# A four-layer block on one core: zero-filled blocks of fixed rows, another order of steps, and 192-channel products cut 128 + 64

## The chip, the cores and the metric

The kernel runs on one core of a Trainium2 chip. The metric is the device time of one execution in microseconds, the median of several runs. The engines are TensorE (PE in the profile, its weight loads PEld), VectorE (DVE), ScalarE (ACT), GpSimd (POOL) and SyncE (SP), which here only issues transfers.

## What is computed

Four images of 16x16 positions with 192 channels pass through four layers: window attention with relative positions and an MLP (L0), a small adapter (L1), full attention and an MLP (L2), and a spectral mixing by Fourier transforms (L3).

```python
# L0: y = layer_norm(x); windows of 14x14 (padded)
attn = softmax((q * scale) @ k.T + rel_h[..., None] + rel_w[:, :, :, None, :])
x = x + window_back(attn @ v @ w_proj + b_proj)
x = x + gelu(layer_norm(x) @ w_fc1 + b_fc1) @ w_fc2 + b_fc2     # 192 -> 768 -> 192
# L1
h = layer_norm(x) @ W1 + b1                                     # 192 -> 12
x = x + (h * sigmoid(1.702 * h)) @ W2 + b2
# L2: 12 heads of 16 over all 256 positions
x = x + softmax(q @ k.T * scale) @ v @ proj_w + proj_b
x = x + gelu(layer_norm(x) @ lin1_w + lin1_b) @ lin2_w + lin2_b
# L3: per block of 24 channels in the spectrum of rfft2
x = x + irfft2(softshrink(relu(X @ w1 + b1) @ w2 + b2))
```

## The kernel before

The four images `a` to `d` each run through the same chain of steps (`CHAIN`): `stats`, `ln`, `qk`, `rel`, `parts`, `v`, `rel_load`, `rel_rows`, `pad`, seven `top` steps, `top_rows`, fourteen `attn` steps, `mix`, `proj`, then `stats`, `ln`, two `fc1`, `fc2`, and the like for the other layers. The string `INTERLEAVE` says in which order: each small letter is the next step of that image, each capital its `sides` step (the loads that spread q and k by side). Every engine and SP's queue walk the same list `ORDER` and do their share of each step, each strictly in that order, waiting on semaphores. So the string fixes what stands ahead of what on every engine.

A product over 192 channels is cut into two halves of 96 rows (`CH`). The activations `xt_all` have 128 rows, of which 32 are zero, so each output block is two full-array matmuls (`kt` 0 and 1). That holds for `qk` (line 654), `v` (667), `fc1` (780) and `hid` (797). Every fp32 matmul stands in the trace as two instructions. The `ln` step transposes the normalised `xhat` in four transposes (643), and ACT copies the result with scale and bias into `xt` (866).

In layer 0's attention each head uses up to 48 rows: 16 of q or k, 28 of relative positions, 3 of masks, 1 of the row maximum. Two sides of the array are used, at row 0 and row 64 (`SIDE`), and the heads are issued so that the sides alternate (lines 588, 602). `top` steps compute logits for the row maximum, which DVE reduces (1086); `attn` S steps compute them again for the exponential on ACT (925), W and P steps treat the small windows and the padding, O steps multiply by v (625), R steps transpose back (754). P's result goes through a small transfer, the pad row (937), which O waits for.

The rows that don't change (masks, one-hot positions) are loaded once for each of three ring buffers (lines 496, 498), from a table of one head that the transfer repeats for six heads. SP issues these twelve at the start, after the images and the first parameters. The parameters come in segments: two for L0 at the first `rel_load`, two for L2 at the second `rel_rows`. After `rel`, the relative terms go to DRAM (887), come back gathered (459), are transposed (687) and go to the ring of q by four transfers for each image (527). The PSUM tile `big` is a ring of three, `one` a ring of two.

Of the kernel before, what the change touches and what calls it, by code (L numbers as in the profile page):

```python
# [40 lines left out]
N = HW * HW  # L41
# [6 lines left out]
CH = C // 2  # L48
F = 4 * C
FM = F // P  # L50
SCALE = HD ** -0.5
# [8 lines left out]
S_ROWS = QK_ROWS + PARTS  # L60
# [12 lines left out]
TOP_AT = MASK_AT + 3  # L73
L_ROWS = TOP_AT + 1
SIDE, NS = 64, NH // 2
# [36 lines left out]
L0_SEGMENTS, L2_SEGMENTS, OVER_REL, OVER_L0 = (2, 3), (4, 5), 6, 7  # L112
# [31 lines left out]
for _l in range(2):  # L144
# [66 lines left out]
def program(nc, x_in, packed, vsmall, consts, rows, table, y_out):  # L211
    ctx = ExitStack()
    with ctx:
# [57 lines left out]
        PLACE_Q, PLACE_G, PLACE_X = QKM * N, NT * NPOS * NH, NT * C + 2 * N  # L271
# [28 lines left out]
        xhat = part(P, at, NT, C)  # L300
        xt = part(CH, at + NT * C, 2, N)
# [17 lines left out]
        q_all, o_all, xt_all = part(P, 0, 2, N), part(P, 0, 2, N), part(P, PLACE_Q + PLACE_G + NT * C, 2, N)  # L319
# [21 lines left out]
        setup_rows = [sem(f"setup_rows{u}") for u in range(B)]  # L341
# [6 lines left out]
        xhat_ready = sem("xhat_ready")  # L348
        qk_step = sem("qk_step")
# [3 lines left out]
        sides_ready = sem("sides_ready")  # L353
# [65 lines left out]
        ln_gb = p_("ln_gb", CH).rearrange("p (i k h) -> p i k h", i=5, k=2)  # L419
# [28 lines left out]

        SIDE_LOADS = 4 * REL_RING
# [18 lines left out]
        def _(sp):  # L468
# [106 lines left out]
        def _(pe):  # L575
# [21 lines left out]
            def queries(out, u, layer, h, tile_):  # L597

                if layer == 1:
                    return mm(out[:, 0:N], qs(u)[0:QK_ROWS, h * N:(h + 1) * N][:, tile_ * P:(tile_ + 1) * P],  # L600
                              ks(u)[0:QK_ROWS, h, :], start=True, stop=True)
# [30 lines left out]

            for stage, k, u, n in ORDER:
                uses = USES.get((stage, k, u, n))
                if stage == "ln":
                    have(pe, "ident")
                    pe.wait_ge(xhat_ready, NTH[stage, k, u] + 1)
# [3 lines left out]
                    for hf in range(2):  # L641
# [770 lines left out]
```

## Time and profile before

| | |
|---|---|
| runs | 335.77, 338.29, 343.24 us, median 338.29 |
| the profiled execution | 338.15 us, its span 336.3 us |
| PE busy | 304.7 us (91%), 2460 matmul instructions |
| DVE, ACT, POOL busy | 180.4, 143.1, 50.5 us |
| mean granted TensorE clock | 0.944 of full speed |
| transferred | 27.27 MB in 19707 packets |

The span is the time from the first to the last instruction of the profiled execution. The rows further down come from views of that one execution. A wait is named after what ended it; the granted clock is a share of 2.4 GHz and takes two levels, 1.00 and 0.50.

### The profile page before, as it was taken

The numbers are of one execution on the slowest core, as the hardware profiler recorded it, in microseconds if no ns is written. First come the engines' busy times: TensorE is split into PE (matmuls) and PEld (weight loads), VectorE is DVE, ScalarE is ACT, GpSimd is POOL, SyncE is SP. The second block draws the span as 40 slices with busy tenths as digits, with TensorE's granted clock in tenths as the row PEclk, the third lists the DMA queues.
The fourth block names the chain that finished last, engine by engine and source line by source line (L and its number), as shares of the span: only waits on it lengthen the run. The fifth ranks groups of instructions, "written<-read, shape, count | busy, mean of one in ns | idle before, by whom it ended". The sixth has DMA issues, their size and how long they took to land.

```text
span 336.3 us, 6367 instructions
## 1 busy us (share of the span) xinstructions
PE 304.7 (91%) x2460; PEld 241.2 (72%) x2460; DVE 180.4 (54%) x439; ACT 143.1 (43%) x257; POOL 50.5 (15%) x107
## 2 busy tenths in 40 slices
PE   0799899799999999998789897889899999999996
PEld 0578577566877888776676775557677896889996
DVE  4703086534268745558278866697754633432033
ACT  2455505022434654555614453524476217551330
POOL 2517451000030102014022201001023001120000
PEclk9999999855599999999999998799799999999999
DMA  7947752930210000003600558230550000000002
GB/s 263 177 136 235 260 160 59 344 99 24 68 43 3 1 2 2 1 2 104 180 3 0 140 142 247 67 87 0 140 146 2 0 4 1 2 2 0 2 15 80
DMA packets 19707, 27.27 MB, mean 81 GB/s; under 512 B 3368, under 2 KB 15896, under 8 KB 19422
## 3 DMA queue, kind: packets, MB, share of 16 engines
q1 hardware_dynamic: 17278, 23.33, 24.2%
q10 hardware_dynamic: 1568, 2.84, 2.4%
q0 software_dynamic: 832, 0.70, 0.8%
q8 instruction: 20, 0.33, 0.4%
q14 instruction: 9, 0.07, 0.1%
HBM read 15.55 MB, written 8.21 MB: 71 GB/s over the span
## 4 chain that ended last, share of the span: by engine, by line
PE 78%; ACT 8%; DMA 7%; issue 3%; DVE 1%; SPq 1%; ACTq 0%; POOL 0%; DVEq 0%; POOLq 0%
PE big L780 12%; PE one L625 7%; PE big L789 7%; PE big L654 7%; PE big L588 6%; PE big L602 4%; PE big L771 4%; PE big L667 3%; PE big L586 3%; DMA area<-area 3%; PE one L643 3%; PE big L600 3%; PE big L848 2%; PE big L687 2%; ACT probs L925 2%
## 5 line engine op out<-in xcount | busy, mean ns | idle before, releaser
L1086 DVE TENSOR_REDUCE top<-big 98x4 f32<-98x784 f32 (+1 forms) x48 | 50.4, 1092 | 22.2 <-PE big L602 12.6
L925 ACT ACTIVATE probs<-big 98x784 f32<-98x784 f32 (+1 forms) x48 | 42.4, 924 | 45.0 <-PE big L588 29.8
L780 PE MATMUL big<-area,par 128*128 128x256 f32 x192 | 43.7, 381 | 0.4 <-ACT area L946 0.3
L780 PEld LDWEIGHTS big<-area,par 128*128 128x128 f32 x192 | 35.7, 190 | 5.8 <-issue 1.2
L1200 POOL TENSOR_TENSOR var<-mv,eps 128x2 f32<-128x2 f32 x20 | 3.9, 195 | 212.9 <-DVE mv L998 212.9
L789 PE MATMUL big<-par,area 128*128 128x192 f32 x192 | 33.2, 329 | 1.5 <-ACT area L946 1.1
L789 PEld LDWEIGHTS big<-par,area 128*128 128x128 f32 x192 | 31.1, 189 | 2.8 <-issue 2.5
L1154 DVE TENSOR_TENSOR x<-big,x 128x384 f32<-128x384 f32 x20 | 11.1, 555 | 36.8 <-PE big L789 22.3
L625 PE MATMUL one<-probs,v 98*32 98x196 f32 (+1 forms) x384 | 26.9, 405 | 2.3 <-DMA area<-area 2.3
L946 ACT ACTIVATE area<-big,par 128x256 f32<-128x256 f32 x48 | 18.7, 479 | 13.1 <-PE big L780 13.0
L654 PE MATMUL big<-area,par 128*128 128x256 f32 x96 | 23.7, 400 | 0.7 <-ACT area L866 0.7
L643 PE MATMUL one<-par,area 128*96 128x128 f32 x80 | 13.1, 291 | 11.8 <-DVE area L1003 8.7
L588 PE MATMUL big<-q_side,k_side 48*98 48x196 f32 x192 | 23.4, 389 | 0.0
L602 PE MATMUL big<-k_side,q_side 47*98 47x196 f32 x192 | 20.2, 348 | 2.2 <-DMA q_side<-rel_turned 2.0
L654 PEld LDWEIGHTS big<-area,par 128*128 128x128 f32 x96 | 18.9, 202 | 4.6 <-issue 1.8
L866 ACT ACTIVATE area<-one,par 96x256 f32<-96x256 f32 x40 | 20.1, 562 | 4.7 <-PE one L643 3.9
L643 PEld LDWEIGHTS one<-par,area 128*96 128x96 f32 x80 | 8.7, 132 | 16.3 <-issue 15.8
L1139 DVE COPY o_raw<-one 128x256 f32<-128x256 f32 x24 | 10.1, 420 | 18.5 <-PE one L629 9.6
L874 ACT ACTIVATE area<-big,qk_bias,par 128x256 f32<-128x256 f32 x24 | 11.8, 562 | 18.8 <-PE big L654 18.8
L602 PEld LDWEIGHTS big<-k_side,q_side 47*98 47x98 f32 x192 | 15.3, 168 | 5.8 <-issue 4.1
L588 PEld LDWEIGHTS big<-q_side,k_side 48*98 48x98 f32 x192 | 17.6, 191 | 2.5 <-issue 1.2
L625 PEld LDWEIGHTS one<-probs,v 98*32 98x32 f32 (+1 forms) x384 | 10.9, 118 | 11.3 <-issue 4.7
(122 smaller groups left out, 465.0 us busy)
## 6 DMA issues: line engine op xcount, KB each, us to landing
rel_scratch<-area ACTq DMA_DIRECT2D x4, 660.0 KB, 4.0
qs<-q_parts SPq DMA_DIRECT2D x4, 576.0 KB, 4.7
ks<-k_main SPq DMA_DIRECT2D x4, 384.0 KB, 5.6
par<-packed SPq DMA_DIRECT2D x1, 1440.0 KB, 6.1
q_side<-rel_turned SPq DMA_DIRECT2D x16, 84.0 KB
par<-packed SPq DMA_DIRECT2D x1, 1154.0 KB, 8.6
k_side<-table SPq DMA_DIRECT2D x6, 192.0 KB
q_parts<-qk_part SPq DMA_DIRECT2D x4, 288.0 KB, 2.8
```

Source lines behind the costliest of these rows:

```text
L588: return mm(out[0:WH, 0:WN], side_of(k_side(u), h, L_ROWS, slice(kt * WH, (kt + 1) * WH)), side_of(q_side(u), h, L_ROWS, slice(0, WN)), st ...
L602: return mm(out[0:WH, 0:WN], side_of(q_side(u), h, TOP_AT, slice(tile_ * WH, (tile_ + 1) * WH)), side_of(k_side(u), h, TOP_AT, slice(0, WN ...
L625: last = mm(out[j * SLOT:(j + 1) * SLOT, 0:cols], v[u][0:rows, kt, g * GH + j, :], probs[ring][0:rows, kt, j, 0:cols], start=kt == 0, stop ...
L643: last = nc.tensor.transpose(out[0:CH, hf * N + t * P:hf * N + (t + 1) * P], xhat[u][:, t, hf * CH:(hf + 1) * CH], ident)
L654: last = mm(out[:, m * N:(m + 1) * N], w_qkv_all[k][:, kt, m * P:(m + 1) * P], xt_all[u][:, kt, :], start=kt == 0, stop=kt == 1)
L771: last = mm(tile(uses[0])[:, t * N:t * N + C], o_all[u][:, kt, t * P:(t + 1) * P], w_proj_all[k][:, kt, :], start=kt == 0, stop=kt == 1)
L780: last = mm(tile(uses[0])[:, m % 4 * N:(m % 4 + 1) * N], w_fc1_all[k][:, kt, m * P:(m + 1) * P], xt_all[u][:, kt, :], start=kt == 0, stop= ...
L789: last = mm(tile(uses[0])[:, t * N:t * N + C], ft[u][:, m, t * P:(t + 1) * P], w_fc2[k][:, m, :], start=m == 0, stop=m == FM - 1)
L866: last = nc.scalar.activation(xt[u][:, hf, :], tile(uses[0])[0:CH, hf * N:(hf + 1) * N], ACT.Identity, bias=ln_gb[:, k, 1, hf:hf + 1], sca ...
L925: nc.scalar.activation(probs[nth % 2][0:rows, kt, :, 0:cols], tile(uses[0])[0:rows, :].rearrange("p (j n) -> p j n", j=GH)[:, :, 0:cols], ...
L946: last = nc.scalar.activation(ft[u][:, m, :], tile(uses[0])[:, m % 4 * N:(m % 4 + 1) * N], ACT.Gelu, bias=b_fc1[:, k, m:m + 1])
L1086: vec.tensor_reduce(into, src, AX.X, ALU.max, negate=True).then_inc(taken[uses[0][0]], 1)
```

## The change

Products over 192 channels are cut into 128 and 64 rows. The weights' last 64 rows are stored twice, in rows 0 to 63 and 64 to 127, and so are the activations: a DVE copy puts channels 128 to 191 of `xhat` a second time behind them, and the transposes give both. In `qk` and `fc1` a new function `by_halves` first issues all 128-row products of a step (heads), then all 64-row products (tails), which take turns between the upper and the lower rows of the array. The third block of `qk` is cut into two of 128 columns. `v` and `hid` use the same cut, without turns: head, tail, head, tail, all tails in the upper rows.

The fixed rows of the rings grow to 48 rows of k and 16 of q for each side, filled up with zeros, and stand in DRAM for all six heads. A head then uses up to 61 rows in layer 0 and 115 instead of 99 in layer 1. Only the first ring is loaded at the start, the others behind the first two `rel_load`. The L0 segments go behind the second and third `rel_rows`, L2's, now three, to the first three `proj` of layer 0, each after a wait of SP for that `proj`. The rows of ones of layer 1 go behind the last `rel_load`. `INTERLEAVE` is another string. The four memsets of `xt_all` are dropped. In the diff, `hid`, the waits for the new semaphores, and the host's packing are left out.

```diff
+TAIL = C - P
+CX = C + TAIL
+HALVES = ((0, TAIL), (TAIL, P))
+FC1_TILES = (((0, 0), (1, 512), (2, 256), (3, 768)), ((4, 0), (5, 512)))
...
-S_ROWS = QK_ROWS + PARTS
+TOP_PARTS_AT = QK_ROWS + 16
+S_ROWS = TOP_PARTS_AT + PARTS
...
-TOP_AT = MASK_AT + 3
+SIDE, NS = 64, NH // 2
+TOP_AT = MASK_AT + 16
...
-    (None, [("w_qkv1", 2 * 3 * C), ("b_proj1", C), ("w_fc1_1", 2 * F)]),
-    (None, [("b_fc2_1", C), ("w_fc2_1", FM * C), ("fw2", FP * 2 * FC), ("fb1", FP), ("fb2", 3 * C)]),
+    (None, [("w_qkv1", 2 * 3 * C), ("b_proj1", C)]),
+    (None, [("w_fc1_1", 2 * F), ("fw2", FP * 2 * FC)]),
+    (None, [("b_fc2_1", C), ("w_fc2_1", FM * C), ("fb1", FP), ("fb2", 3 * C)]),
...
 INTERLEAVE = (
-    "ababaacdcdabAabcdaaabcbdabBacaadaaacabbdaaaaaabbbbbdababaacabaaCcabbabbbbcDaaccdbbbabcccbadbbccabddbcdbb"
-    "dacccccbcddadbbacccccadbcacddacdcdaccabcdbccadbcddcdddbbddaaddbcaaddcbdbccaddcaaacbbacdadbababbaaaadabbd"
-    "bacdadabccbbbdccbccadcabdcbbbadbdaccbccbcbcabbcacabcdddccbdbcddcadbcdcdadddddddaddbcdadbdcdcdbcddcdcdcda"
-    "dbcd"
+    "aaaaAbcbacabdcadbbBbacabcccdaaaaaaabaCbdcaaaaaacbbbbdbbaabaaccbadaacbabbadbbbcaDadcbbbadcbcabddbbabddbcd"
+    "bbacccacbcadbbcdabcdccbccaccdacdddcbaddccbadddcadaabdbcdddcdbccddbcdbabacdaccabdcaaddbbacaaadcbbbaabdaac"
+    "baaddacabbbdacbcaccbccdacbbddbbaccbbccbccbacbbdccacabdddcbcdbcddbdaccddadddddddaddbcdadbddccdbcddcdcdcdb"
+    "dcad"
 )
...
-            for r in range(REL_RING):
+            def fixed_rows(r):
                 for side in range(2):
                     at = side * SIDE
-                    sp.dma_start(k_ring[r][at + REL_AT:at + L_ROWS, :, :], b_over(table[0:L_ROWS - REL_AT, :], NS))\
-                      .then_inc(sides_ready, 16)
-                    sp.dma_start(q_ring[r][at + MASK_AT:at + TOP_AT, :, :], b_over(table[L_ROWS - REL_AT:, :], NS))\
-                      .then_inc(sides_ready, 16)
+                    sp.dma_start(k_ring[r][at + REL_AT:at + SIDE, :, :], table[0:SIDE - REL_AT, :, :])\
+                      .then_inc(sides_ready[r], 16)
+                    sp.dma_start(q_ring[r][at + MASK_AT:at + TOP_AT, :, :], table[SIDE - REL_AT:, :, :])\
+                      .then_inc(sides_ready[r], 16)
+            fixed_rows(0)
             sp.dma_start(con[:, :], consts).then_inc(const_loaded, 16)
-            for r in range(ATT_RING):
-                sp.dma_start(ks_ring[r][QK_ROWS:S_ROWS, :, :].rearrange("p h n -> p (h n)"), rows).then_inc(const_loaded, 16)
...
-                if (stage, NTH.get((stage, k, u))) == ("rel_load", 0):
-                    for segment in L0_SEGMENTS:
-                        load(segment)
-                if (stage, NTH.get((stage, k, u))) == ("rel_rows", 1):
-                    for segment in L2_SEGMENTS:
-                        load(segment)
+                if stage == "rel_rows" and 0 < NTH[stage, k, u] < 3:
+                    load(L0_SEGMENTS[NTH[stage, k, u] - 1])
+                if stage == "rel_load" and NTH[stage, k, u] + 1 < REL_RING:
+                    fixed_rows(NTH[stage, k, u] + 1)
+                if (stage, k) == ("proj", 0) and NTH[stage, k, u] < len(L2_SEGMENTS):
+                    sp.wait_ge(*filled(uses[0]))
+                    load(L2_SEGMENTS[NTH[stage, k, u]])
                 if (stage, k, u, n) == LAST_STEP["rel_load"]:
...
+                    for r in range(ATT_RING):
+                        sp.dma_start(ks_ring[r][QK_ROWS:P, :, :].rearrange("p h n -> p (h n)"), rows).then_inc(tops_ready, 16)
+                        sp.dma_start(qs_ring[r][QK_ROWS:TOP_PARTS_AT, :], rows[0:TOP_PARTS_AT - QK_ROWS, :]).then_inc(tops_ready, 16)
...
+            def by_halves(blocks):
+                for i, (out, lhsT, rhs, _) in enumerate(blocks):
+                    mm(out, lhsT[:, 0, :], rhs[:, 0, :], start=i < 2, stop=False, skip_group_check=True)
+                for out, lhsT, rhs, side in blocks:
+                    rows_ = slice(*HALVES[side])
+                    last = mm(out, lhsT[rows_, 1, :], rhs[rows_, 1, :], start=False, stop=True, skip_group_check=True)
+                return last
...
-                    pe.wait_ge(xhat_ready, NTH[stage, k, u] + 1)
+                    pe.wait_ge(twin_ready, NTH[stage, k, u] + 1)
...
-                    for m in range(QKM):
-                        for kt in range(2):
-                            last = mm(out[:, m * N:(m + 1) * N], w_qkv_all[k][:, kt, m * P:(m + 1) * P],
-                                      xt_all[u][:, kt, :], start=kt == 0, stop=kt == 1)
+                    w = w_qkv_all[k]
+                    blocks = [(out[:, 0:N], w[:, :, 0:P], xt[u], 0), (out[:, 512:512 + N], w[:, :, P:2 * P], xt[u], 1)]
+                    for t in range(NT):
+                        at = t * 512 + N
+                        blocks.append((out[:, at:at + P], w[:, :, 2 * P:3 * P], xt[u][:, :, t * P:(t + 1) * P], t))
+                    last = by_halves(blocks)
...
-                        for kt in range(2):
-                            last = mm(out[0:hi - lo, col:col + C], xt_all[u][:, kt, lo:hi],
-                                      w_qkv_all[k][:, kt, 2 * C:3 * C], start=kt == 0, stop=kt == 1)
+                        for kt, rows_ in enumerate((P, TAIL)):
+                            last = mm(out[0:hi - lo, col:col + C], xt[u][0:rows_, kt, lo:hi],
+                                      w_qkv_all[k][0:rows_, kt, 2 * C:3 * C], start=kt == 0, stop=kt == 1)
...
-                    for m in range(4 * n, min(4 * n + 4, FM)):
-                        for kt in range(2):
-                            last = mm(tile(uses[0])[:, m % 4 * N:(m % 4 + 1) * N], w_fc1_all[k][:, kt, m * P:(m + 1) * P],
-                                      xt_all[u][:, kt, :], start=kt == 0, stop=kt == 1)
+                    last = by_halves([(tile(uses[0])[:, col:col + N], w_fc1_all[k][:, :, m * P:(m + 1) * P], xt[u], i % 2)
+                                      for i, (m, col) in enumerate(FC1_TILES[n])])
...
-                        vec.memset(xt_all[u][CH:P, :, :], 0.0).then_inc(setup_rows[u], 1)
...
                     last.then_inc(xhat_ready, 1)
+                    dve.wait_ge(xhat_ready, NTH[stage, k, u] + 1)
+                    vec.tensor_copy(xhat[u][:, :, C:CX], xhat[u][:, :, P:C]).then_inc(twin_ready, 1)
```

## Rows read from the trace of the kernel before

**Rows 1.** the page: busy us (share of the span) xinstructions of each engine.
```profile
PE 304.7 (91%) x2460; PEld 241.2 (72%) x2460; DVE 180.4 (54%) x439; ACT 143.1 (43%) x257; POOL 50.5 (15%) x107
```

**Rows 2.** the page: chain that ended last, share of the span by engine.
```profile
PE 78%; ACT 8%; DMA 7%; issue 3%; DVE 1%; SPq 1%; ACTq 0%; POOL 0%; DVEq 0%; POOLq 0%
```

**Rows 3.** stretches: length, busy us (xinstructions) of PE PEld DVE ACT POOL, PEclk, DMA, GB/s.
```profile
64.70:92.00 27.30, 26.99 (x209) 18.77 (x211) 10.06 (x35) 8.36 (x13) 0.00 (x0) 0.50 0.29 84
92.00:130.00 38.00, 37.68 (x390) 31.27 (x389) 26.22 (x67) 17.13 (x27) 5.44 (x10) 1.00 0.04 11
130.00:208.00 78.00, 69.24 (x548) 55.20 (x547) 50.67 (x116) 38.36 (x71) 11.71 (x22) 1.00 0.29 79
215.00:238.80 23.80, 19.78 (x168) 13.80 (x170) 20.10 (x41) 11.91 (x19) 1.75 (x3) 1.00 0.20 51
```

**Rows 4.** timeline 45 to 95 us: start us, us, engine, line, [idle before <-releaser].
```profile
57.77 1.01 SPq L471 DMA_DIRECT2D par<-packed  x2
...
59.58 3.84 PE L602 MATMUL big<-k_side,q_side 47*98 47x196 f32 x40 [0.86 <-DMA q_side<-rel_turned]
...
65.01 1.53 PE L625 MATMUL one<-probs,v 98*32 98x196 f32 x16 [1.59 <-DMA area<-area]
```

**Rows 5.** chain in order of time: start us, us, what.
```profile
50.61 1.84 PE big L687 x9
...
59.54 5.43 DMA area<-area
...
115.03 0.84 PE big L602 x8
...
119.97 1.50 PE big L588 x16
...
125.96 0.80 PE big L608 x24
126.76 5.38 PE big L780 x24
...
295.53 5.18 PE big L780 x24
```

**Rows 6.** timeline 53.5 to 55 us: weight loads inside one `v` step.
```profile
53.85 0.51 PEld L667 LDWEIGHTS big<-par,area 128*60 128x60 f32 x4 [0.25 <-issue]
```

**Rows 7.** groups by line, shapes apart: out<-in xcount | busy us, mean ns | idle before.
```profile
L1139 DVE COPY o_raw<-one 128x256 f32<-128x256 f32 x24 | 10.1, 420 | 18.5 <-PE one L629 9.6 <-PE one L625 8.9
...
L1146 DVE TENSOR_TENSOR area<-one,o_inv 128x128 f32<-128x128 f32 x24 | 7.0, 291 | 0.8
...
L848 PE MATMUL big<-area,par 80*128 80x192 f32 x32 | 6.6, 329 | 0.0
...
L848 PE MATMUL big<-area,par 128*128 128x192 f32 x16 | 3.9, 326 | 0.0
```

**Rows 8.** waits: engine, line waited for: us in total, times, longest us.
```profile
PE one L643 <- DVE area L1003: 8.7, 2, 8.0
...
PE one L643 <- issue: 2.7, 4, 1.4
```

**Rows 9.** timeline 0 to 50 us, as in rows 4.
```profile
4.71 0.70 POOL L1202 TENSOR_TENSOR rstd<-var,half 128x2 f32<-128x2 f32 x1
...
7.21 0.64 DVE L1003 TENSOR_SCALAR area<-x,mv,rstd 128x192 f32<-128x192 f32 x2
...
9.72 1.06 PE L643 MATMUL one<-par,area 128*96 128x128 f32 x4 [0.67 <-DVE area L1003]
...
27.92 2.27 SPq L471 DMA_DIRECT2D par<-packed  x2
...
34.64 3.29 SPq L527 DMA_DIRECT2D q_side<-rel_turned  x4
...
41.89 2.24 PE L602 MATMUL big<-k_side,q_side 47*98 47x196 f32 x24 [1.17 <-DMA q_side<-rel_turned]
...
43.31 5.38 DVE L1086 TENSOR_REDUCE top<-big 98x4 f32<-98x784 f32 x6 [4.07 <-PE big L602]
```

More of the change, by code:

```diff
@@ L352, in program @@
         sides_loaded = [sem(f"sides_loaded{u}") for u in range(B)]
-        sides_ready = sem("sides_ready")
+        sides_ready = [sem(f"sides_ready{r}") for r in range(REL_RING)]
+        tops_ready = sem("tops_ready")
         rel_written = [sem(f"rel_written{u}") for u in range(B)]
@@ L640, in _ @@
                     out = tile(uses[0])
-                    for hf in range(2):
-                        for t in range(NT):
-                            last = nc.tensor.transpose(out[0:CH, hf * N + t * P:hf * N + (t + 1) * P],
-                                                       xhat[u][:, t, hf * CH:(hf + 1) * CH], ident)
+                    for t in range(NT):
+                        nc.tensor.transpose(out[:, t * P:(t + 1) * P], xhat[u][:, t, 0:P], ident)
+                    for t in range(NT):
+                        last = nc.tensor.transpose(out[:, N + t * P:N + (t + 1) * P],
+                                                   xhat[u][:, t, P:CX], ident)
                     last.then_inc(full[uses[0][0]], 1)
@@ L795, in _ @@
                         pe.wait_ge(*count)
-                    for kt in range(2):
-                        last = mm(tile(uses[0])[0:HID, 0:N], ad_w1_all[:, kt, :], xt_all[u][:, kt, :],
+                    for kt, rows_ in enumerate((P, TAIL)):
+                        last = mm(tile(uses[0])[0:HID, 0:N], ad_w1_all[0:rows_, kt, :], xt[u][0:rows_, kt, :],
                                   start=kt == 0, stop=kt == 1)
@@ L865, in _ @@
                     for hf in range(2):
-                        last = nc.scalar.activation(xt[u][:, hf, :], tile(uses[0])[0:CH, hf * N:(hf + 1) * N],
+                        last = nc.scalar.activation(xt[u][:, hf, :], tile(uses[0])[:, hf * N:(hf + 1) * N],
                                                     ACT.Identity, bias=ln_gb[:, k, 1, hf:hf + 1],
@@ L872, in _ @@
                     act.wait_ge(*filled(uses[0]))
+                    out = tile(uses[0]).rearrange("p (b n) -> p b n", b=2)
                     for m in range(QKM):
-                        last = nc.scalar.activation(qk[u][:, m, :], tile(uses[0])[:, m * N:(m + 1) * N], ACT.Identity,
+                        src = out[:, m, 0:N] if m < 2 else out[:, :, N:N + P]
+                        into = qk[u][:, m, :] if m < 2 else qk[u][:, m, :].rearrange("p (t n) -> p t n", t=NT)
+                        last = nc.scalar.activation(into, src, ACT.Identity,
                                                     bias=qk_bias[:, k, m:m + 1], scale=qk_scale[:, m:m + 1])
@@ L908, in _ @@
                     for p in range(PARTS * k):
-                        row = QK_ROWS + p
+                        row = TOP_PARTS_AT + p
                         act.dma_start(qs(u)[row:row + 1, :].rearrange("o (h n) -> o h n", h=NH),
@@ L944, in _ @@
                     act.wait_ge(*filled(uses[0]))
-                    for m in range(4 * n, min(4 * n + 4, FM)):
-                        last = nc.scalar.activation(ft[u][:, m, :], tile(uses[0])[:, m % 4 * N:(m % 4 + 1) * N], ACT.Gelu,
+                    for m, col in FC1_TILES[n]:
+                        last = nc.scalar.activation(ft[u][:, m, :], tile(uses[0])[:, col:col + N], ACT.Gelu,
                                                     bias=b_fc1[:, k, m:m + 1])
@@ L1266, in side_table @@
 def side_table():
-    table = np.zeros((L_ROWS - REL_AT + 3, N), np.float32)
+    table = np.zeros((SIDE - REL_AT + TOP_AT - MASK_AT, N), np.float32)
     r, c = grid()
@@ L1275, in side_table @@
     table[TOP_AT - REL_AT] = 1.0
-    table[L_ROWS - REL_AT:] = windows() == np.arange(1, 4)[:, None]
+    table[SIDE - REL_AT:SIDE - REL_AT + 3] = windows() == np.arange(1, 4)[:, None]
     return table
@@ L1334 @@
            ("L2_conv_ln1_g", "L2_conv_ln1_b"), ("L2_conv_ln2_g", "L2_conv_ln2_b")]
-    put("ln_gb", half_rows, np.stack([a[n].reshape(2, CH) for pair in lns for n in pair]).reshape(20, CH).T)
+    put("ln_gb", every, np.stack([split_rows(a[n][:, None]) for pair in lns for n in pair], 1))
     names = [("L0_conv_w_qkv", "L0_conv_b_qkv", "L0_conv_w_proj", "L0_conv_b_proj", "L0_conv_w_fc1", "L0_conv_b_fc1",
@@ L1344 @@
         w = a[n[0]].reshape(C, 3, C)
-        put(f"w_qkv{i}", half_rows, halves(np.concatenate([(side_rows, qk_rows)[i](w[:, :2]), w[:, 2]], 1)))
+        put(f"w_qkv{i}", every, split_rows(np.concatenate([(side_rows, qk_rows)[i](w[:, :2]), w[:, 2]], 1)))
         put(f"bv{i}", every, np.broadcast_to(a[n[1]][2 * C:], (P, C)))
@@ L1348 @@
         put(f"b_proj{i}", every, np.broadcast_to(a[n[3]], (P, C)))
-        put(f"w_fc1_{i}", half_rows, halves(a[n[4]]))
+        put(f"w_fc1_{i}", every, split_rows(a[n[4]]))
         put(f"w_fc2_{i}", every, a[n[6]].reshape(FM, P, C).transpose(1, 0, 2))
@@ L1364 @@
     put("pad_mask", slice(0, SMALL), pad_mask)
-    put("ad_w1", half_rows, halves(a["L1_conv_W1"]))
+    put("ad_w1", every, split_rows(a["L1_conv_W1"]))
     put("ad_b1", slice(0, HID), a["L1_conv_b1"])
```

40 lines of the change are left out of this document (22 added, 18 removed).

## The prediction, made before the changed kernel had run

> **What bounds the kernel now.** I read the totals first, then the chain that ended last, then the table by stretch, and last the places where the tensor engine (PE) stood idle. The totals put PE at 304.7 us of a 336.3 us span and every other engine at 180.4 or less [rows 1]. The chain agrees: 78% of the span is matmuls, 8% ACT, 7% transfers [rows 2]. So three things set the time: the matmul work, the clock it runs at, and the gaps. In the table by stretch the reader is to see that 64.7 to 92.0 us ran at the lower clock level (0.50, that is 1.2 instead of 2.4 GHz) with PE busy 26.99 of 27.30 us [rows 3]. That work is worth 13.5 us at the full level. The clock fell after small row-split products (L588, L602) among which PE stood idle twice, 0.86 and 1.59 us, each time for a transfer [rows 4]. From 92.0 it is at the full level again. In 130 to 208 and 215 to 238.8 us PE was idle 78.0 - 69.24 + 23.8 - 19.78 = 12.8 us [rows 3].
>
> **Unit prices of PE work.** Every fp32 product is two instructions. 24 of them with 256 columns take 5.18 us, 0.216 each [rows 5], so 128 columns are priced at 0.108 and 196 at 0.165. Row-split products run two at a time: 8 of L602 take 0.84 us and 16 of L588 take 1.50, so 8 more cost 0.66, which is 0.165 a pair [rows 5]. A pair costs what one costs.
>
> The third price decides. The same 24 instructions of L780 take 5.38 us right behind L608, which uses the array split in two row halves, 0.20 more than behind full-array products [rows 5]. The loss does not come from a semaphore: inside one `v` step the weight loads wait 0.25 us where the tile goes from 98 to 60 columns [rows 6]. L687 goes to and fro between 98 and 60 rows; its nine transposes take 1.84 us against 9 x 0.108 = 0.97, which is 0.14 for each of six changes, counting the one into the step [rows 5]. So a change of split costs 0.14 to 0.25 us; I take 0.17 as the mean over tile widths. The Trainium skill (TensorEngine Tiling (Array Packing), Tiling Modes) says that going to another tiling mode, and not merely to another tile, drains the engine; the 0.20 us agree. By the same page of the Trainium skill a contraction of 64 rows or less brings up to twice the speed; that alone would end the packing's sum at -15.5 us, the drain ends it near -1.
>
> **The packing, term by term, at full clock.** `qk`, 8 times: 12 x 0.216 = 2.59 us becomes heads of 4 x 0.216 + 4 x 0.108 = 1.30 and paired tails of 2 x 0.216 + 2 x 0.108 = 0.65; saved 0.64 x 8 = 5.1. `fc1`, 8 times (both steps): 24 x 0.216 = 5.18 becomes 12 x 0.216 + 6 pairs x 0.216 = 3.89; saved 1.29 x 8 = 10.4. Together -15.5 us. The two of a pair go to different PSUM banks, as in L588. Against it stand the changes of split. Each `by_halves` step adds one inside and mostly one behind it: 24 x 2 = 48. `v` and `hid` put unpaired 64-row tails between 128-row heads, so they save nothing and only pay: 4 more in each of the 4 `v` steps of layer 0, about 4 in each of layer 1, one in each of 4 `hid`: 36. Counted over the two orders with every step's tile shapes I get 157 changes before and 242 after: +85 x 0.17 = +14.5. **Net -1.0 us**, between -3.6 (0.14 each) and +5.8 (0.25 each).
>
> More rows in the attention products (48 to 61, 99 to 115) cost nothing: L848 takes 329 ns with 80 rows and 326 with 128 [rows 7]. The `ln` transposes get 128 weight columns instead of 96; if the streamed columns set the pace that is nothing, if the weights do, 80 x 0.108 / 4 = 2.2 us. I take nothing, as L780 keeps 0.108 per 128 columns with 128 weight columns.
>
> **The twin copy.** Each of 20 LayerNorms gets a DVE copy of 128x128 ahead of the transposes. It is not in the trace; the nearest rows are 0.291 us (128x128) and 0.420 (128x256) [rows 7]. I take 0.29 and, as an estimate, 0.06 for its wait: 0.35. On DVE that is 7 us in all, hidden in an engine busy 54%. On the chain it counts where PE waits for these transposes, which it did 6 times [rows 8]: **+2.1 us**; 0 if the new order covers them, 7.0 if all are bare.
>
> **The start.** Before, DVE takes b's statistics ahead of a's normalisation: a's `rstd` is done at 4.71 + 0.70 = 5.41, L1003 starts at 7.21; and b's transposes at 9.72 sit ahead of a's `qk` [rows 9]. The new order does a alone first, 1.5 to 2 us sooner. Most of it is lost again, since a's `rel_rows` then stands behind b's, c's and d's `ln`, two `v`, two `qk` and a `rel`, 14 us. What remains is the wait behind it: SP issued the four loads of a's query rows from 34.64 to 37.9, with the two parameter loads of 27.92 in flight, and PE waited 1.17 us at 41.89 [rows 9]. These two loads move behind the second and third `rel_rows`, and PE gets c's `rel` and `v` and d's `qk` (some 7.5 us) as cover. So **-1.3 us** (0 to -2.5). The fixed rows of the first ring alone stand at SP's head, 4 issues instead of 12; the other rings' (1.5 MB, packets of 6 KB) go behind the gathers, and the next thing queued on SP is b's side rows, not needed for 20 us.
>
> **The light stretch, 45 to 92 us.** The 1.59 us wait was for a's pad row: issued at 59.54, landed after 5.43 us [rows 5], behind two parameter loads (2.6 MB) issued at 57.77 [rows 4]. Those go to the projections now, and one of 0.78 MB comes near it. The new order has six `top` steps of b between P and O, not five; DVE does six in 5.38 us [rows 9], which is the cover. Pad row and cover are about equal, so I take **-1.5** of the 2.45. With these waits goes what stood ahead of the fall of the clock. If 64.7 to 92.0 runs at the full level, 13.5 us go; DVE (10.06) and ACT (8.36) have room [rows 3]. I take **-12**; if the clock falls again, 0.
>
> **The other moves.** SP now waits for a's `proj` ahead of d's six side loads. By SP's pace of 0.8 us an issue [rows 9] they take some 5 us and, as an estimate from the 5.43 above, at most 5 to land; PE has some 11 us ahead of d's first `top` (`rel_rows`, three `top`, two S, two O, half an `fc1`). Covered, barely. In layer 1 the order puts more ahead of `top_rows` and less behind it, the same sum, so I leave the 12.8 us of idle (-6 to +6).
>
> **Sum**, against this execution's own 338.15 us (span 336.3, 1.85 around it; the median of the runs is 338.29): -1.0 + 2.1 - 1.3 - 1.5 - 12 = -13.7, so **324 us**.
>
> **Rivals.**
> *The clock falls again* (0.24), because a new gap opens there. For it: 2.45 us of idle came ahead of it before. Against: both waits had a cause that is moved. Then 338.15 - 1.0 + 2.1 - 1.3 = 338, within 330 to 342.
> *Slower: a second fall* (0.13). SP's wait for a's `proj` makes d's sides late, at d's first `top`. From some 1.6 us of idle, what preceded the first fall, the stretch of c and d behind it runs low as a's and b's did: 338 + 13.5 = 352. Against: 11 us of cover, and 92 to 130 us ran at 1.00 [rows 3].
> *The changes of split are hidden* (0.09): tails load under the heads, 324 - 14.5 = 310. The Trainium skill (TensorE: Matmul & The Clock Gate, Part 3) has weight loads pulled ahead of running matmuls where row groups don't conflict; the 0.25 us of [rows 6] speak against it here.
> *The change doesn't do what it says: the tails don't pair* (0.06), since they accumulate onto what the heads left: 324 + 15.5 = 340. Against: [rows 5].
>
> **Chances.** The forecast has 0.48, its own range is 316 to 331. The range of all cases, 310 to 341, leaves out the second fall and the ends of two others. A measurement of this kernel tells 2% (6.8 us) from no change. Faster, below 331.5: 0.46 + 0.02 + 0.09 = 0.57. Slower, above 345: 0.13 + 0.01 = 0.14. Between: 0.29.
>
> **What would show it.** `fc1` near 4.7 us an image instead of 5.2, `v` dearer by some 0.7, weight loads idle about 0.2 us at each change of split; granted clock 1.00 from 60 to 92 us, else the first rival; no gap over 1 us on PE between 40 and 92. The forecast is wrong if PE's busy time at full clock falls by over 8 us, if the clock stays low for over 20 us anywhere, or if gaps over 2 us stand ahead of d's `top` or the logits of layer 1.

## The result, and the profile after

| | before | after |
|---|---|---|
| median of four runs | 339.28 us (335.77 to 343.24) | 323.48 us (322.20 to 325.80) |
| profiled execution, its span | 338.15, 336.3 us | 322.93, 320.9 us |
| mean granted clock, listed | 0.944 | 0.989 |

The ratio is 0.9575, with a 95% interval from 0.9469 to 0.9681; it leaves out before's slowest run, 343.24 us, as one in the slower state. The forecast was 324.0 us.

First the page of the kernel after: busy time of the engines, the clock in 40 slices, and the chain by engine; they answer to [rows 1] and [rows 2].

```profile
PE 291.6 (91%) x2492; PEld 219.7 (68%) x2492; DVE 182.5 (57%) x455; ACT 139.9 (44%) x255; POOL 50.5 (16%) x107
...
PEclk9999997999999999999999999979999999999999
...
PE 77%; DMA 7%; ACT 6%; issue 4%; DVE 3%; ACTq 1%; SPq 1%; POOL 0%; DVEq 0%; POOLq 0%
```

The table by stretch, for PE alone (length, busy, instructions, granted clock, DMA share, GB/s), answers to [rows 3]:

```profile
45.00:64.70 19.70, 19.48 (x186) 0.91 0.78 183
64.70:92.00 27.30, 26.68 (x319) 1.00 0.53 126
92.00:130.00 38.00, 37.92 (x376) 1.00 0.13 39
130.00:208.00 78.00, 68.73 (x572) 1.00 0.40 111
215.00:238.80 23.80, 22.26 (x193) 0.97 0.37 101
```

The stretch from 64.7 to 92 us, at 0.50 before, is at 1.00. To see what that is worth, take the start and the stretches at the lower level out of each trace. First before, then after; the row of the start prints 1.00 only because the clock's record begins with its first rise, and the listed mean clock leaves the start out too.

```profile
0.00:13.53 13.53, 4.87 (x15) 1.00 0.91 237
64.73:92.03 27.30, 27.02 (x209) 0.50 0.29 84
208.09:214.91 6.82, 6.37 (x37) 0.50 0.31 124
238.81:242.22 3.41, 3.41 (x21) 0.50 0.89 243
```

```profile
0.00:18.45 18.45, 8.55 (x26) 1.00 0.75 185
52.59:56.00 3.41, 3.41 (x7) 0.50 0.26 74
213.01:216.43 3.42, 3.42 (x18) 0.50 0.00 0
```

Halve PE's busy time in these rows and it is work at the full level, if a product at the lower level takes twice as long. Before: 304.7 - (4.87 + 27.02 + 6.37 + 3.41) / 2 = 283.9 us. After: 291.6 - (8.55 + 3.41 + 3.42) / 2 = 283.9 us. But for the stretch of 27 us the halving gives too little. In the kernel before with its loads one step later (an experiment below), the same 209 products of the same program ran at the full level (the row counts two more, at its edges):

```profile
63.71:79.45 15.74, 15.52 (x211) 1.00 0.38 93
```

They took 15.5 us there, and again 15.5 where PE's idle time ahead of them was filled, but 27.0 here, 1.74 times as long. So the stretch cost 11.5 us and not 13.5, and **PE's work fell by some 2 us**, from 285.9 to 283.9. The span fell by 15.4 us: 13.1 are PE's busy time, 11.1 of them the clock (13.0 less in the low stretches, 1.8 more at the start) and 2.0 the work. The other 2.3 us are idle time, 31.6 before and 29.3 after.

**The clock is not the same in every run.** Along with the experiments, the kernel before ran 32 times. Its granted clock lay between 0.929 and 0.995, and its time went with it:

```
clock  0.929   0.940   0.954   0.964   0.979   0.984   0.989   0.995
us     343.72  341.35  335.54  333.79  330.00  328.74  325.27  325.33
```

A straight line through the 32 is 615.1 - 291.7 x clock, on average 0.8 us off (2.4 at most). So 0.01 of clock is 2.9 us, and without knowing the clock of a run nothing smaller can be read from its time. Before's 0.944 in the profiled execution, against 0.985 on average in after's four runs, is 12.0 us. In the table, "at equal clock" is a kernel's mean time less the line at its mean clock. Single runs lie up to 3.2 us off their kernel's entry, so entries that are 2 us apart are hardly told apart. The listed clock leaves the start out, so the two kernels with products at the start owe a part of their entries to that.

| kernel | median, us | clock | at equal clock, us |
|---|---|---|---|
| after | 323.48 | 0.985 | -3.9 |
| packing alone | 342.83 | 0.937 | -0.1 |
| order alone | 339.39 | 0.948 | +1.3 |
| rows and loads alone | 332.33 | 0.982 | +3.0 |
| all but packing | 328.39 | 0.984 | +0.3 |
| all but the order | 335.87 | 0.965 | +2.3 |
| before, idle filled | 330.66 | 0.980 | +1.1 |
| before, loads one step later | 333.48 | 0.969 | +2.3 |
| after, full tails in `v`, `hid` | 322.50 | 0.982 | -6.2 |
| after, `fc1` in more groups | 326.59 | 0.986 | -0.9 |
| after, products at the start | 324.64 | 0.977 | -5.9 |
| after, second ring later | 330.35 | 0.974 | -0.2 |
| after, three together | 320.06 | 0.985 | -7.5 |

### The profile page after: what moved, and what is told of

Its sections match the earlier page's. It is cut to its first block, busy times and chain, and to the rows that moved or that the text cites. A ratio compares the mean times of both kernels' runs of the same rounds, so it can differ in the third digit from the quotient of the medians.

```text
span 320.9 us, 6440 instructions
## 1 busy us (share of the span) xinstructions
PE 291.6 (91%) x2492; PEld 219.7 (68%) x2492; DVE 182.5 (57%) x455; ACT 139.9 (44%) x255; POOL 50.5 (16%) x107
## 4 chain that ended last, share of the span: by engine, by line
PE 77%; DMA 7%; ACT 6%; issue 4%; DVE 3%; ACTq 1%; SPq 1%; POOL 0%; DVEq 0%; POOLq 0%
PE big L809 10%; PE big L646 10%; PE big L649 6%; PE big L598 6%; PE one L635 6%; PE big L688 4%; PE big L793 3%; PE big L698 3%; PE big L612 3%; PE big L596 3%; DMA qs<-area 3%; PE big L868 3%; PE big L610 2%; ACT probs L948 2%; PE one L661 2%
## 5 line engine op out<-in xcount | busy, mean ns | idle before, releaser
L646 PE MATMUL big<-area,par 128*128 128x256 f32 (+1 forms) x160 | 38.1, 379 | 2.2 <-ACT area L886 1.3
L646 PEld LDWEIGHTS big<-area,par 128*128 128x128 f32 x160 | 28.3, 197 | 9.6 <-issue 6.4
L1177 DVE TENSOR_TENSOR x<-big,x 128x384 f32<-128x384 f32 x20 | 11.1, 554 | 34.8 <-PE big L809 25.8
L635 PE MATMUL one<-probs,v 98*32 98x196 f32 (+1 forms) x384 | 23.3, 360 | 0.9 <-DMA area<-area 0.6
L649 PE MATMUL big<-area,par 64*128 64x256 f32 (+1 forms) x160 | 22.8, 397 | 0.0
L886 ACT ACTIVATE area<-one,par 128x256 f32<-128x256 f32 x40 | 20.4, 571 | 3.1 <-PE one L663 2.5
L612 PE MATMUL big<-k_side,q_side 60*98 60x196 f32 x192 | 19.7, 339 | 1.8 <-DMA q_side<-rel_turned 1.7
L598 PE MATMUL big<-q_side,k_side 61*98 61x196 f32 x192 | 20.1, 339 | 0.0
L688 PE MATMUL big<-par,area 128*98 128x192 f32 (+5 forms) x80 | 19.9, 358 | 0.0
L1024 DVE TENSOR_SCALAR area<-x,mv,rstd 128x192 f32<-128x192 f32 x40 | 16.2, 447 | 5.0 <-POOL rstd L1225 4.9
L661 PE MATMUL one<-par,area 128*128 128x128 f32 x40 | 8.7, 300 | 10.4 <-DVE area L1028 6.9
L612 PEld LDWEIGHTS big<-k_side,q_side 60*98 60x98 f32 x192 | 14.7, 162 | 4.5 <-issue 2.7
L610 PE MATMUL big<-ks,qs 112*128 112x256 bf16 x96 | 14.2, 280 | 2.6 <-ACT probs L948 1.8
```

What stands on the lines that cost most here:

```text
L598: return mm(out[0:WH, 0:WN], side_of(k_side(u), h, L_ROWS, slice(kt * WH, (kt + 1) * WH)), side_of(q_side(u), h, L_ROWS, slice(0, WN)), st ...
L610: return mm(out[:, 0:N], qs(u)[0:TOP_PARTS_AT, h * N:(h + 1) * N][:, tile_ * P:(tile_ + 1) * P], ks(u)[0:TOP_PARTS_AT, h, :], start=True, ...
L612: return mm(out[0:WH, 0:WN], side_of(q_side(u), h, TOP_AT, slice(tile_ * WH, (tile_ + 1) * WH)), side_of(k_side(u), h, TOP_AT, slice(0, WN ...
L635: last = mm(out[j * SLOT:(j + 1) * SLOT, 0:cols], v[u][0:rows, kt, g * GH + j, :], probs[ring][0:rows, kt, j, 0:cols], start=kt == 0, stop ...
L646: mm(out, lhsT[:, 0, :], rhs[:, 0, :], start=i < 2, stop=False, skip_group_check=True)
L649: last = mm(out, lhsT[rows_, 1, :], rhs[rows_, 1, :], start=False, stop=True, skip_group_check=True)
```

## Experiments: the parts alone

The diff was taken apart into packing (`by_halves`, the twin copy, the cut of `v` and `hid`), rows and loads (even fixed rows, and the places of all loads), and the order (the string alone).

Packing alone:

```diff
+                    last = by_halves(blocks)
...
+                    vec.tensor_copy(xhat[u][:, :, C:CX], xhat[u][:, :, P:C]).then_inc(twin_ready, 1)
```

> Only the 128 + 64 cut of the 192-channel products, with the twin copy; order of steps, fixed rows and load places as before. Theory (each change of the array's split costs 0.14 to 0.25 us and eats the packing): within 2% of before, 336 to 342 us, low clock after 64 us as before. Rival (the cut itself brought the 15.8 us): 323 to 327 us.

The order alone:

```diff
 INTERLEAVE = (
...
-    "dbcd"
+    "dcad"
 )
```

> Only the new string of steps; loads, fixed rows and cut as before. Theory: the L2 loads still start behind the second rel_rows, ahead of the pad row, so a gap stays at O and the clock falls in about half of the cases; 328 to 340 us. Rival (the order is what matters): 322 to 327 us.

Rows and loads alone:

```diff
+            fixed_rows(0)
...
+                if stage == "rel_load" and NTH[stage, k, u] + 1 < REL_RING:
+                    fixed_rows(NTH[stage, k, u] + 1)
...
+                if (stage, k) == ("proj", 0) and NTH[stage, k, u] < len(L2_SEGMENTS):
+                    sp.wait_ge(*filled(uses[0]))
+                    load(L2_SEGMENTS[NTH[stage, k, u]])
```

> Only the fixed rows in even zero-filled blocks and the new places of the parameter loads; order and cut as before. Theory (the late pad row behind 2.6 MB of loads let the clock fall): pad row lands within 4 us, the granted clock stays 1.00 over most of 64 to 92 us, 323 to 330 us. Rival (only the new order covers that wait): 336 to 341 us, low clock as before.

All but the packing (both other diffs together):

> The changed kernel with the old cut of 96 + 96 rows and no twin copy. Theory: packing is worth about nothing, 321 to 326 us, as the changed kernel. Rival: 335 to 339 us, as the cut brought the gain.

All but the order (the string of before, the rest of after):

> The kernel after with the order of steps of the kernel before: packing, fixed rows in even blocks and the moved loads are kept. Theory (each part is worth about the same whatever stands with it: packing 0 to -5 us, measured against fixed rows and loads alone at 332.3): 327 to 332 us, so the order is worth 4 to 8 us. Rival (the new order matters only to the clock, which the moved loads alone already keep up): 323 to 326 us, as the kernel after.

Beside the first four, the kernel before had a median of 336.03 us, beside the last 335.13. Of the three parts alone, only rows and loads lift the clock, from 0.94-0.96 to 0.98. Packing alone and the order alone leave the low stretch where it was or move it, and gain nothing. Rows and loads with the packing but in the old order fall back to 0.965 and to the time of the kernel before: 335.87 us missed both of its expected ranges. Without packing, 328.39 us missed both as well, and so did rows and loads alone, at 332.33; packing alone, at 342.83, lies just above its theory's range.

At equal clock the parts do not add up. None of them gains alone, nor do the two pairs that ran; packing with the order did not run. All three are 4.2 us better than without packing and 6.2 better than with the old order. With rows and loads in place, the order alone gains 2.7 us and the packing alone 0.7, the two together 6.9. So each is worth more beside the other. The 0.7 lies within the scatter. In PE's work, packing takes away 2.0 us: 293.3 busy less half of 5.00, 6.35 and 3.41 at the lower level is 285.9 without it, 283.9 with it. The rest is idle time, 32.9 us without packing and 29.3 with it. These are the largest waits of PE behind the start without packing, and then the same list with it (engine, line, what it waited for: us in total, times, longest):

```profile
PE big L592 <- DMA qs<-area: 4.8, 3, 2.4
PE big L693 <- issue: 2.4, 1, 2.4
PE big L606 <- ACT probs L932: 2.1, 4, 1.1
PE big L606 <- ACT area L953: 2.0, 2, 1.9
...
PE one L649 <- issue: 1.7, 4, 1.0
PE big L787 <- DVE top L1093: 1.6, 1, 1.6
```

```profile
PE big L596 <- DMA qs<-area: 4.5, 3, 2.2
PE one L661 <- issue: 2.9, 4, 1.2
PE big L610 <- ACT probs L948: 1.8, 3, 1.1
...
PE big L612 <- DMA q_side<-rel_turned: 1.7, 1, 1.7
```

Without packing PE waits at the step that takes a's gathered rows (L693, 2.4 us; the profile names nothing that ended it), for ACT's copies (L606, 2.0) and ahead of an `fc1` (L787, 1.6). With it the last two are 0.7 and at most 1.0, the first is gone from the list, and one other of 1.7 us has come. Why the shorter steps fit better was not followed further.

## Experiments: what let the clock fall

Two edits of the kernel before separate PE's idle time at 58.7 and 63.4 us from the transfers around it. The first gives PE something to do there and leaves every transfer in place:

```diff
+            def filler(into, n):
+                for count in inputs(into):
+                    pe.wait_ge(*count)
+                for _ in range(n):
+                    mm(tile(into)[:, 0:N], w_qkv_all[0][:, 0, 0:P], w_qkv_all[0][:, 0, P:P + N], start=True, stop=True)
...
+                    if (k, u, n) == (0, 1, 0):
+                        filler(uses[0], 2)
...
+                    if (kind, k, u, g) == ("O", 0, 0, 0):
+                        filler(uses[0], 4)
```

> The kernel before, with six fp32 products of 128x256 that nobody reads (0.43 us each at the full clock), issued by PE where it stood idle: two ahead of the first `top` of b (0.86 us idle) and four ahead of a's first O (1.59 us idle, for the pad row). They go into the PSUM buffer that the step behind them overwrites. All transfers stay where they were, the burst of 412 GB/s at 60 to 65 us among them. Theory (PE's idle time ahead of 64.7 us lets the clock fall): the granted clock stays at 1.00 from 64.7 to 92, and with 2.6 us more work the kernel takes 324 to 330 us. Rival (the transfers, or the products of 47 and 48 rows, let it fall): the lower clock stays for 20 us or more from about 64.7, and the time is that of the kernel before, 334 to 344 us, plus up to 0.3 us.

The second moves the transfers:

```diff
-                if (stage, NTH.get((stage, k, u))) == ("rel_rows", 1):
+                if (stage, NTH.get((stage, k, u))) == ("rel_rows", 2):
                     for segment in L2_SEGMENTS:
```

> The kernel before, with one edit: the two parameter loads that SP issued behind the second `rel_rows` (57.77 us) are issued behind the third one. Theory (the 1.59 us of idle for a's pad row came from these loads, and the clock fell for that idle time): the pad row lands in about 2 us in place of 5.4, PE's wait ahead of a's first O goes, the clock stays at 1.00 up to about 92 us unless the loads make a new wait later, and the time is 324 to 330 us. Rival (the idle time was not what let the clock fall): the wait goes, the low stretch stays, 333 to 342 us.

With 2.6 us of useless work more, the kernel took 330.66 us (327.25 to 333.21) where the kernel before took 336.85; the ratio is 0.980, from 0.968 to 0.992. Its clock lay between 0.967 and 0.988, that of seven runs of the kernel before beside it between 0.938 and 0.964. Its stretches for PE:

```profile
45.00:64.70 19.70, 19.63 (x188) 1.00 0.49 156
64.70:92.00 27.30, 27.07 (x337) 1.00 0.36 109
```

The second took 333.48 us (329.63 to 341.75; ratio 0.988, from 0.979 to 0.998), with clocks from 0.955 to 0.979:

```profile
45.00:64.70 19.70, 18.85 (x207) 1.00 0.29 74
64.70:92.00 27.30, 25.19 (x294) 0.94 0.62 169
```

In both profiled executions the fall at 64.7 us is gone. The first shows that idle PE is what lets this fall happen: transfers are as they were, and the products too but for the useless ones. The second shows where the idle time came from, since no wait stands ahead of a's first O any more, though no product was added and the 0.84 us ahead of b's first `top` stayed (the next idle time there is 1.88 us ahead of 84.5, and the clock is low from 86.3 to 89.7). Both lie above the 324 to 330 us of their theories and gain less than 12 us. The stretch itself cost 11.5, the useless products take 2.6, and some of the time comes back as waits further on: read at the same instructions of both traces, the first one's lead is 10.4 us at the end of the stretch and 8.6 us at the end.

Idle time is not needed for every fall. In the kernel after the clock fell at 52.59 us, and in the kernel without packing at 54.45, for 3.4 us each, with PE busy nearly throughout ahead of it:

```profile
44.33:52.59 8.26, 8.04 (x85) 1.00 0.83 137
46.00:54.45 8.45, 8.11 (x86) 1.00 0.83 138
```

With the old order it fell so at 75.64 (8.42 us busy in the 8.64 ahead). In all three, nearly all products ahead are small ones: `top` or S steps on the split array, gathered rows, transposes. Whether such products alone let the clock fall, or keep it low (in the long stretch before, it stayed low though PE was busy 27.02 of 27.30 us), no run separates.

## Experiments: the price of a change of split

Full tails in `v` and `hid` take 36 changes out, with the lower rows of the weights zero:

```diff
-                        for kt, rows_ in enumerate((P, TAIL)):
+                        for kt, rows_ in enumerate((P, P)):
```

> The kernel after, with the tails of `v` and `hid` as full products of 128 rows in place of 64 (their weights have zeros below), so that the array is never split inside these steps. Theory (each change of split costs 0.1 to 0.2 us of PE's time, in the open): `v` falls from 2.74 to about 2.25 us in layer 0 and from 1.89 to about 1.50 in layer 1, 4 steps each, and `hid` by about 0.2 four times: -4.3 us of work, about 319 to 321 us in all. Rival (the changes inside `v` are covered, or the time is set by the transfers and waits around them): 323 to 324 us, the same as the kernel after.

Two blocks' heads and tails at a time in the first `fc1` step put 16 in:

```diff
-                    last = by_halves([(tile(uses[0])[:, col:col + N], w_fc1_all[k][:, :, m * P:(m + 1) * P], xt[u], i % 2)
-                                      for i, (m, col) in enumerate(FC1_TILES[n])])
+                    blocks = [(tile(uses[0])[:, col:col + N], w_fc1_all[k][:, :, m * P:(m + 1) * P], xt[u], i % 2)
+                              for i, (m, col) in enumerate(FC1_TILES[n])]
+                    for i in range(0, len(blocks), 2):
+                        last = by_halves(blocks[i:i + 2], i == 0)
```

> The kernel after, with the first `fc1` step of each image cut into two groups, two blocks' heads and then their tails each, in place of four heads and four tails: 16 more changes of split, nothing else added. Theory (a change costs 0.155 us of PE's time wherever it stands): an image's first `fc1` step, heads and tails from 117.02 to 120.0 us in the profile of the kernel after, takes 0.3 us more, eight times, 2.5 us in all; if PE's work alone sets the time, 326 us. Rival, from the run with full `v` tails, where 6.4 us less of PE's work gave about 1 us: the steps are dearer by the same 0.3 us, but the time moves by 0 to 1 us, 323 to 324.5.

The groups of `v` (L688) after and with full tails (busy us, mean ns):

```profile
L688 PE MATMUL big<-par,area 128*98 128x192 f32 (+5 forms) x80 | 19.9, 358 | 0.0
```

```profile
L688 PE MATMUL big<-par,area 128*98 128x192 f32 (+2 forms) x80 | 15.3, 333 | 0.0
```

That is 4.6 us for 32 changes, 0.14 each. The chain through one image's `fc1`, after:

```profile
117.02 1.92 PE big L646 x8
118.95 1.06 PE big L649 x8
120.01 1.06 PE big L646 x4
121.07 0.63 PE big L649 x4
```

and in two groups:

```profile
120.77 1.06 PE big L646 x4
121.83 0.63 PE big L649 x4
122.46 1.06 PE big L646 x4
123.52 0.63 PE big L649 x4
124.16 1.06 PE big L646 x4
125.22 0.63 PE big L649 x4
```

1.92 + 1.06 = 2.98 us became 3.38: two changes more, 0.40 us, 0.2 each. The price is real at both places, but the time seems to answer to it at only one. In `fc1` it came out whole: 323.48 became 326.59 us at the same clock, 3.1 us for 16 changes. In `v` and `hid`, where PE's work fell by some 6 us, 1.0 us came out in the median, between theory and rival, and 2.3 at equal clock. Four runs of each fix such a difference to some 2.5 us either way. Three of layer 0's four `v` steps stand in the first 45 us, ahead of the wait for a's query rows, and layer 1's stand between 148 and 228 us, where PE is idle most. That this is why they count less is argued from their places, not shown by a run.

## Experiments: the start

Products on zeros fill PE's first 6 us, so that the clock rises sooner:

```diff
+                if (stage, k, u) == ("ln", 0, 0):
+                    pe.wait_ge(setup_zero, 2)
+                    for _ in range(5):
+                        mm(tile(uses[0])[:, 0:N], hid_g[0][:, 0:P], hid_g[0][:, 0:N], start=True, stop=True)
```

> The kernel after, with five fp32 products of 128x256 on zeros (0.86 us each at the lower clock) ahead of the first transposes, from about 1.7 to 6.1 us, where PE has nothing to do. Theory (the clock rises only after PE has worked for some time, and in the kernel after the short transposes and paired tails of the start delay that to 18.5 us): it rises at 9 to 12 us, a's `qk` (2.90 + 1.65 us) and `rel` (3.94 us) run at nearer half of that, and the time falls by 2 to 4 us, to 320 to 321.5. Rival (products on zeros do not count, or the start is set by the LayerNorms and loads): 323 to 324 us.

The second ring's fixed rows (0.77 MB, not the 0.38 that the expectation has) go one `rel_load` later, behind a's query rows; the edit moves the third ring's by one `rel_load` too:

```diff
-                if stage == "rel_load" and NTH[stage, k, u] + 1 < REL_RING:
-                    fixed_rows(NTH[stage, k, u] + 1)
+                if stage == "rel_load" and 0 < NTH[stage, k, u] < REL_RING:
+                    fixed_rows(NTH[stage, k, u])
```

> The kernel after, with the four loads of the second ring's fixed rows (0.38 MB, issued by SP at 28.1 to 31.2 us) one `rel_load` later, where those of the third ring are issued, so behind a's query rows. Nothing needs them ahead of b's first `top` at 58 us. Theory (a's query rows, issued from 36.0 to 39.4 us, land as late as 44.2 because these fixed rows and b's side rows share the transfer engines, which are busy 98 to 107% of the time from 30 to 42 us): PE's idle 1.69 us ahead of the first `top` falls to 0.7 or less and that `top` starts at 43.3 us or sooner; the whole kernel gains at most 1 us. Rival (b's side rows and the gathers alone, or the landing itself, set it): the first `top` stays at 44.0 to 44.6 us. The whole time does not tell the two apart.

The chain through the start of the kernel after, up to the first `top` (L612) and on to a's first O (L635):

```profile
9.26 2.90 PE big L646 x8
12.16 1.61 PE big L649 x8
...
15.47 3.94 PE big L698 x8
...
33.29 1.84 PE big L708 x9
...
38.59 5.49 DMA q_side<-rel_turned
44.33 0.92 PE big L612 x8
...
62.89 4.43 DMA area<-area
67.36 0.87 PE one L635 x16
```

With products on zeros the clock rises at 7.2 us, `rel` takes 2.49 us, and PE leaves it 3.7 us sooner. Two transfers take the lead back (PE's timeline):

```profile
13.13 2.49 PE L702 MATMUL big<-par,area 128*128 128x330 f32 x8 [1.76 <-DVE par L1036]
...
42.17 4.72 PE L612 MATMUL big<-k_side,q_side 60*98 60x196 f32 x48 [1.48 <-DMA q_side<-rel_turned]
...
66.81 0.87 PE L635 MATMUL one<-probs,v 98*32 98x196 f32 x16 [2.62 <-DMA area<-area]
```

The pad row was issued 2.4 us sooner, at 60.49, and needed 6.28 us in place of 4.43. The lead was down to 0.55 us there, and the clock fell behind this wait and once more at 171 us. The median is 324.64 us, no gain. Theory and rival were each right in half: products on zeros do count for the clock, and transfers set the end of the early part here.

With the rings later, the wait ahead of the first `top` fell from 1.69 to 0.36 us, as the theory had it. From the last issue of a's query rows to that `top` it took 4.40 us (40.14 to 44.54) in place of 5.74 (38.59 to 44.33). But the `top` did not start sooner, at 44.54 us where 43.3 had been expected: the clock rose only at 21.5 us in this execution, so PE, and the query rows with it, came 1.5 us later. And the eight loads of two rings now stood from 45.7 to 53.8 us, among the gathers and ahead of b's query rows:

```profile
44.54 4.72 PE L612 MATMUL big<-k_side,q_side 60*98 60x196 f32 x48 [0.36 <-DMA q_side<-rel_turned]
...
57.17 1.90 PE L708 MATMUL big<-par,area 98*112 98x98 f32 x9 [2.07 <-DMA area<-rel_scratch]
60.79 1.63 PE L598 MATMUL big<-q_side,k_side 61*98 61x196 f32 x8 [1.71 <-DMA q_side<-area]
```

A wait of 3.31 us for the pad row followed, the clock was low from 59.0 to 69.3 and from 76.1 to 82.9, and the median was 330.35 us. That the whole would gain, by at most 1 us, was wrong: a wait of 1.7 us was exchanged for 7 us. The profiled execution is the slowest of the four.

## Experiment: three together

Full tails, products on zeros, and products on the identity where PE was idle in every run:

```diff
+                    if (kind, k, u, g) == ("O", 0, 0, 0):
+                        filler(uses[0], 8)
+                    if (k, n) == (1, 0) and u < 2:
+                        filler(uses[0], (6, 8)[u])
```

> The kernel after with three things together: full tails in `v` and `hid` (6.4 us less of PE's work), the five products on zeros at the start (clock up at 7.2 us in place of 18.5), and products on the identity that nobody reads (0.22 us each) where PE sat idle in every run: eight ahead of a's first O of layer 0, six and eight ahead of the first logits of a and b in layer 1. Theory (the start's 3.7 us and the tails' work were lost because PE then waited longer and its clock fell for it; with the waits filled the clock stays): lower clock for 3.4 us or less behind 10 us, no fall behind a's first O, and 316 to 320 us. Rival (what was lost was lost to the transfers of the first 70 us, which none of this moves, whatever the clock): 321 to 324 us.

320.06 us in six runs (319.00 to 321.57): at the upper edge of the theory's range, and the fastest of all. The clock did not fall behind a's first O, nor anywhere after 47 us. It did fall before, for 3.4 us at 9.5 and, against the theory's "3.4 us or less", for 6.8 later. The lead of the first products was lost at the first `top`, 4.40 us of idle at 38.28 for a's query rows, and the clock was low from 40.2 to 47.1 us.

## Why the prediction held, and where it did not

- **The clock (-12).** Right in cause, and near in size: 12.0 us by the line, 13.0 in PE's busy time behind the start of the two profiles, 11.1 with the start. The 13.5 us that the prediction put on the stretch is halved busy time; it cost 11.5, as the same products at the full level show. That the idle time let it fall is shown by the filled kernel; that it stood waiting for the pad row behind the parameter loads, by the moved loads. More than the stretch foretold went into it: the falls at 208 and 238 us went or became shorter too, a new one came at 52.6, and the start took 1.8 back. And the forecast took the one profiled execution for the kernel. Before's clock runs from 0.929 to 0.995, with a mean of 0.958, and its median time in the 32 runs is 336.1 us; two of its 32 runs, at 0.995, took 325 us, where after's took 322 to 326. That the execution read was at 0.944 is chance, and the gain that it gives is larger than the kernel's usual one.
- **The price of a change of split (0.17, bounds 0.14 and 0.25).** Right: 0.14 in `v`, 0.2 in `fc1`. The Trainium skill (TensorEngine Tiling (Array Packing), Tiling Modes) says that another tiling mode drains the engine; both runs, which added and removed changes of split, agree. `fc1` took 4.67 us against 4.7 foretold. `v` of layer 0 went from 2.25 to 2.90 us on the timeline, 0.65 against 0.7.
- **The packing (-1.0) and the twin copy (+2.1).** The work fell by 2.0 us, more than the 1.0 taken but inside its bounds. The copy's wait, taken at +2.1, was mis-sized: PE waited 2.9 us for transposes behind the start, 2.7 before and 1.7 without packing, so +0.2 to +1.2. Missing from the sum is the idle time that the packing saves in the new order, 3.6 us. The step "The packing, term by term, at full clock" had no place for it.
- **The start (-1.3).** Wrong. The first `top` came at 44.33 us in place of 41.89, and 40.6 was foretold. a's `qk` did start 1.5 us sooner (9.26 for 10.78). But PE's idle time ahead of the first `top` is 11.6 us in both traces (41.89 - 30.34 busy, 44.33 - 32.75 busy), so nothing was gained, and the clock took 1.8 us. Two things were overlooked. PE stayed at the lower level until 18.5 us in place of 13.5, so `rel` took 3.94 us, not 2.46; the products on zeros show that this can be had back. And the moved parameter loads made room that b's side rows and the second ring's fixed rows took: a's query rows landed 5.49 us behind the last issue, and PE waited 1.69 us in place of 1.17 although it had more to do ahead of it. The second ring's part in that is shown by its move, by the 4.40 us from issue to `top` in place of 5.74.
- **The light stretch (-1.5).** PE's idle ahead of b's first `top` and a's first O, 2.45 us before, was 0.62 after. The pad row took 4.43 us to land, and six `top` steps covered it.
- **The other moves (0).** d's sides were in time. b's first logits of layer 1 waited 2.25 us, which had been named as a sign against the forecast; the clock fell for 3.4 us behind it. Idle time was 9.27 us in 130 to 208 and 1.54 in 215 to 238.8, 10.8 against 12.8 in the same stretches before, in which other work stands, as the kernel after is ahead.
- **The gap over 1 us between 40 and 92 us** that should not have been was there, at 42.64.
- **The sum.** That 323.48 us lies half a us from the forecast is partly luck: the start came out 3 us worse, and the low stretches behind it, the copy's wait and the packing came out better by as much.

## What to carry to other kernels

Read the granted clock of every run before reading its time: two kernels can be compared only at the same clock, and a kernel that loses 4% to it in one execution may lose none in the next. Count PE's work at one clock level and its idle time apart; here the clock was 11 of the 15.4 us, the work 2. And do not take a product at the lower level for twice one at the full level without a look: the same 209 products took 1.74 times as long. A transfer that is moved is paid for where it lands, so ask of each new place which small transfer PE waits for there.

## What was not expected of the hardware

- Useless products made a kernel faster: 2.6 us of them took 6 us off the kernel before, since the clock stayed up where it had fallen. Products on zeros raise the clock as well, at 7.2 us in place of 18.5. The Trainium skill (TensorE: Matmul & The Clock Gate, Part 1) has the clock low by default and released by activity, and says that how many products run at the lower level at a start differs from run to run of one kernel. The first agrees with these runs; the second no run here shows, with one trace for each kernel. Here it was not the start alone: runs of the kernel before differ by 19 us, along with a mean clock that leaves the start out.
- A small transfer did not land in step with its issue. The pad row took 4.43 us to land, and 6.28 when it was issued 2.4 us earlier among the same side rows.
- What makes the clock fall in one run of the kernel before and not in the next stays open; no run here controls it.
